# Matmuls without a use ahead of a feed-forward and inside two turns of windowed attention

## The diff under test

Ahead of FF0's first transposition TensorE makes 14 matmuls of 512 columns from the constant headsel into PSUM bank 0; nothing reads them, and the bank is written again by FF0's first up-projection. In WA's turns 0 and 1 the two matmuls of each top step are written three times, to the same place with the same operands (each with start=True), so 32 more matmuls a turn; only the last carries the semaphore.

```diff
@@ -826,6 +826,8 @@
         ROUNDS = [(c, gg) for c in range(NC) for gg in range(2)]
         U = 4
 
+        WARM_TOPS, WARM_PASSES = 3, 14
+
@@ -1061,7 +1063,7 @@
                     pe.wait_ge(top_taken, 2 * (k - 2))
                 else:
                     pe.wait_ge(cat_ready, len(EARLY_CATS))
-                for s in range(2):
+                for s in list(range(2)) * (WARM_TOPS if n < 2 else 1):
                     m = (c * QBANKS + u) * 2 + s
                     lo, cols = keys_of(m)
                     mm = pe.matmul(ps[:, k % 3, s * QWIN:s * QWIN + cols], q_apart[n % 2][:, 2 * u + s, :], kcat[:, g, lo:lo + cols],
@@ -1143,6 +1145,10 @@
                 mm.then_inc(wa_out_mm, 1)
             elif what == "turn":
                 bank_free(pe, step)
+                if step == ("turn", FF0, 0):
+                    for _ in range(WARM_PASSES):
+                        pe.matmul(ps[:, 0, :], headsel[:, 0, :], headsel[:, 0:4, :].rearrange("p f c -> p (f c)"),
+                                  start=True, stop=True)
                 turn_pe(pe, *step[1:])
```

## What the kernel has to compute

```python
x = L0_attn_inputs                                   # 8 x 1024 x 128, one batch element a core
x = x + _layernorm(_L0_attn_ref(_layernorm(x), ...)) # linear attention, 16 heads of 64, then gamma, beta
x = x + _layernorm(_L0_ffn_ref(_layernorm(x), ...))
x = x + _layernorm(_L1_attn_ref(_layernorm(x), ...)) # 16 heads of 8, 68 looks back by 0 to 192 tokens
x = x + _layernorm(_L1_ffn_ref(_layernorm(x), ...))

def _L0_ffn_ref(x, ...):                             # 128 -> 512 -> 512 -> 512 -> 128
    h = silu(_tlin(x, w1_w, w1_s)) * _tlin(x, w2_w, w2_s)
    h = gelu(_tlin(h, h1_w, h1_s)); h = gelu(_tlin(h, h2_w, h2_s))
    return _tlin(h, w3_w, w3_s)

def _L1_attn_ref(x, ...):                            # softmax over the valid offsets
    scores = einsum('bhnd,bhnod->bhno', q, K_all) * scale + pos_bias.T[None, :, None, :]
    scores = jnp.where(valid[None, None], scores, -jnp.inf)
    out = einsum('bhno,bhnod->bhnd', softmax(scores), V_all)
    return flat * sigmoid(x @ Wgate.T + bgate) @ Wout.T + bout
```

## Baseline

| | |
|---|---|
| median of 3 runs (lowest, highest) | 358.54 us (355.68, 359.31) |
| profiled execution | 358.57 us |
| span of the slowest core (core 4) in it | 356.8 us |
| spans of the 8 cores | 350.2 to 356.8 us |
| mean granted TensorE clock of the 8 cores | 0.908 (core 4) to 0.951 |
| TensorE, VectorE, ScalarE, GpSimd busy on core 4 | 84%, 56%, 44%, 29% |

### One profiled run, no edit

The page is one execution under the profiler, slowest core; times in us unless marked ns, Lnnn a source line. Parts: engine busy times, 40 slices in busy tenths (PEclk is TensorE's granted clock), DMA queues, the critical chain, the costliest instruction groups (busy, mean ns, idle before and its releaser), DMA issues.

```text
span 356.8 us, 5257 instructions; the slowest of 8 cores (350.2 to 356.8 us)
## 1 busy us (share of the span) xinstructions
PE 298.3 (84%) x1928; PEld 240.5 (67%) x1928; DVE 198.1 (56%) x665; ACT 156.3 (44%) x248; POOL 104.4 (29%) x99
## 2 busy tenths in 40 slices
PE   0699999987499699697694989999879898979991
PEld 0399877687377477485683877878758766757781
DVE  0820102479777737866845668787641106483865
ACT  2254344600157458442310754533325538645860
POOL 1377300222315102740436022412227200430331
PEclk9999999999579789988655899999989999989997
DMA  6799900000000000004304012731840000000001
GB/s 173 179 229 275 172 13 3 0 2 0 2 0 0 1 2 0 0 0 92 57 2 88 0 32 53 137 58 35 181 118 2 2 0 2 0 0 2 0 29 31
DMA packets 40178, 17.58 MB, mean 49 GB/s; under 512 B 28788, under 2 KB 37080, under 8 KB 40152
## 3 DMA queue, kind: packets, MB, share of 16 engines
q1 hardware_dynamic: 35656, 10.08, 14.1%
q0 software_dynamic: 4208, 6.51, 8.1%
q10 hardware_dynamic: 288, 0.65, 0.7%
HBM read 12.09 MB, written 0.55 MB: 35 GB/s over the span
## 4 chain that ended last, share of the span: by engine, by line
PE 54%; DVE 22%; POOL 10%; issue 6%; ACT 5%; DMA 2%; POOLq 0%; DVEq 0%
PE ps L1092 6%; PE ps L435 4%; PE ps L1118 4%; PE ps L91 4%; PE ps L92 3%; PE ps L1099 3%; PE ps L93 3%; POOL rstd L278 3%; DVE z L352 3%; DVE ps L1221 3%; POOL hid_lo L791 3%; DVE stats L259 3%; PE ps L1067 3%; PE ps L696 2%; PE ps L695 2%
## 5 line engine op out<-in xcount | busy, mean ns | idle before, releaser
L1171 ACT ACTIVATE prob<-ps 128x512 f32<-128x512 f32 (+2 forms) x64 | 35.7, 560 | 44.0 <-PE ps L1099 42.6
L695 PE MATMUL ps<-hid_hi,h 128*128 128x512 f32 x128 | 53.7, 419 | 1.4 <-POOL hid_lo L791 1.4
L278 POOL TENSOR_TENSOR rstd<-rstd,minus_half 128x4 f32<-128x4 f32 x18 | 18.7, 1038 | 117.0 <-DVE rstd L265 117.0
L696 PE MATMUL ps<-hid_lo,h 128*128 128x512 f32 x128 | 52.3, 409 | 0.0
L1221 DVE CUSTOM_DVE_ANT_0 ps<-ps,bias_q 128x224 f32<-128x224 f32 (+6 forms) x128 | 43.6, 397 | 11.7 <-PE ps L1067 11.4
L383 PE MATMUL ps<-ident,xn 128*128 128x128 f32 x32 | 8.9, 407 | 28.3 <-DVE xn L284 23.7
L1067 PE MATMUL ps<-kcat,q_apart 128*128 128x224 f32 (+6 forms) x128 | 28.0, 320 | 5.2 <-DMA q_apart<-qcat 3.0
L695 PEld LDWEIGHTS ps<-hid_hi,h 128*128 128x128 f32 x128 | 25.3, 197 | 9.9 <-POOL hid_lo L791 3.1
L757 ACT ACTIVATE hid_hi<-ps,ff_scale 128x512 fp32r<-128x512 f32 x32 | 22.3, 696 | 21.4 <-PE ps L696 21.4
L791 POOL TENSOR_TENSOR hid_lo<-gelu,hid_hi 128x512 fp32r<-128x512 f32 x16 | 20.2, 1293 | 38.6 <-ACT gelu L761 38.6
L1099 PEld LDWEIGHTS ps<-qcat,k_apart 128*128 128x128 f32 x152 | 26.9, 193 | 5.2
(11 more groups left out here) (161 smaller groups left out, 677.3 us busy)
## 6 DMA issues: line engine op xcount, KB each, us to landing
h<-in_L_h1t POOLq DMA_DIRECT2D x2, 1024.0 KB, 11.8
h<-in_L_h2t POOLq DMA_DIRECT2D x2, 1024.0 KB, 13.2
q_apart<-qcat SPq DMA_DIRECT2D x32, 64.0 KB, 2.2
k_apart<-kcat SPq DMA_DIRECT2D x16, 88.0 KB, 2.8
bias_k_lo_raw<-bias_by_distance SPq DMA_DIRECT2D x2, 512.0 KB, 17.3
k_apart<-kcat SPq DMA_DIRECT2D x16, 64.0 KB, 2.1
wk_raw<-in_L_WK ACTq DMA_DIRECT2D x1, 512.0 KB, 5.6
x<-in_x SPq DMA_DIRECT2D x2, 256.0 KB, 8.0
```

The source lines that it names most:

```text
L278: nc.gpsimd.tensor_tensor(rstd[:, cols], rstd[:, cols], minus_half[:, :], ALU.pow).then_inc(rstd_ready, 1)
L695: pe.matmul(ps[:, bank, :], w[:, k, o * P:(o + 1) * P], hid_hi[i][src][:, k, :], start=(k == 0), stop=False)
L696: return pe.matmul(ps[:, bank, :], w[:, k, o * P:(o + 1) * P], hid_lo[i][src][:, k, :], start=False, stop=(k == NB - 1))
L1171: nc.scalar.activation(prob[:, k % SLOTS, cols], ps[:, ring_bank(step), cols], ACT.Exp).then_inc(prob_ready, 1)
```

## Expected

The prediction took TensorE's low clock after pauses to lengthen the chain of waits: 358.5 - 1.3 (passes) - 1.0 (copies: 2.5 gained less 1.5) = 356.2 us, range 352.0 to 360.5.

## Measured

New time over old: 1.0069, so slower.

The kernel with the change takes 361.63 us (median of 17 runs, 359.93 the fastest) against 359.31 us (17 runs) for the kernel before, timed beside it: a ratio of 1.0069, with a 95% interval of 1.0045 to 1.0093. It is slower, by about 2.5 us. The ratio leaves out executions in which the cores of one die ran some per cent longer at a lower clock. The profiled execution took 361.52 us, and its cores' spans are 356.3 to 359.7 us.

What follows compares the result with a forecast made beforehand.

Steps and rivals of the forecast that it cites:

- the copies cost 1.5 us: Windowed attention's turns 0 and 1: tripled top matmuls, 2.7 us a turn at 2.4 GHz, 4.8 at 1.2, cost 1.5 us.
- The way that the prediction named for the other side: Both turns stay at 1.2 GHz, copies delay VectorE and the first feed-forward's last normalisation: 363 us; slower by over 1%: 0.16.
- a high clock between 171 and 187 us is worth 2.5 us: Windowed attention's projections and values: 4 to 5 us of TensorE at half speed on the chain; high clock gains about 2.5 us.
- the passes bring back the clock for the up-projections: 1.3 us: First feed-forward: transpositions end 0.4 us late, sixteen up-projection matmuls take 3.7 us instead of 6.3; net 1.3 us earlier.

## Review

### Why the prediction was wrong

**The main cause.** The kernel became slower because the copies in turn 0 held VectorE back. Written three times, the top matmuls of the windowed attention's first turn take TensorE longer than VectorE needs to reduce their results, and VectorE's list of steps leads straight from that turn into the first feed-forward's last normalisation, which is on the chain that sets the end. In the profiled execution VectorE's reductions of turn 0 end 3.1 us later after the windowed attention's first cast (21.43 us instead of 18.35, of which 2.7 us arise within the turn), the normalisation starts 3.1 us later, and the second half's cast comes 2.6 us later. The copies of turn 0 alone took 364.87 us (ratio to the kernel before 1.0101, 1.0036 to 1.0166); the copies of turn 1 alone 360.81 us (0.9971, 0.9937 to 1.0004); the 14 passes alone 361.42 us (0.9994, 0.9964 to 1.0024). So turn 0's copies make the loss and the two other parts don't.

**Most of their cost is the clock that they run at.** The turn begins behind a pause of 1.75 us of TensorE, and on nearly every core the clock falls to 1.2 GHz within 3 us of its first matmul. These times are from the traces of all eight kernels, each core by itself, from the turn's first matmul to the end of VectorE's last reduction, and beside them how long the clock was low on the way:

| top matmuls in turn 0 | clock high throughout | low for 3.4 us | low for 6.8 us |
|---|---|---|---|
| once | | 6.4 to 7.1 us | 7.2 |
| twice | 6.7 | 8.2 | 9.2 to 9.5 |
| three times | 7.9 | 9.5 | 11.1 to 11.2 |

Beside the 7.05 us of once, three copies cost 0.9 us at 2.4 GHz and two nothing; with part of the turn at 1.2 GHz three cost 2.5 to 4.1. Once is nearly indifferent to the clock, since VectorE sets the pace. With turn 0's copies and 8 more matmuls in the pause ahead of them, the clock stayed high on all cores, the 36 matmuls of the first six steps took 4.3 us instead of 5.6 to 7.5, and the kernel took 362.44 us (1.0049, 1.0023 to 1.0074). The turn began 1.2 us later in that run, 0.3 us of it by the filling itself and 0.9 us by queries that were ready later. The Trainium skill, "TensorE: Matmul & The Clock Gate", section "Wait — 56ns, not 53.3ns?", states 426.7 ns from start to start for 512 columns at the low clock and 215.7 ns at the high one. Here the distance is 0.43 us at 0.50, which agrees, and 0.23 us at 1.00, which is more; the measurement decides.

**The step "the copies cost 1.5 us".** This term was mis-sized: turn 0's time grew by 2.7 us in the mean of the cores (7.05 to 9.74). The prices in the prediction were right: 0.6 us for three pairs of 224 columns at the high clock, 0.7 us for VectorE's two reductions, 1.2 us at the low clock, where the traces show 1.28 us a step against 0.70. What was wrong was to price the term near the high clock, while the profile of before had the clock at 0.83 from 160 to 170 us with the fall inside this very turn on every core. It also left out the first step, whose extra copies alone keep VectorE waiting 0.4 us longer even at the high clock. The way that the prediction named for the other side, VectorE and the normalisation held back by copies at 1.2 GHz, is what happened, in turn 0 only and so for 361.6 us and not 363.

**The step "a high clock between 171 and 187 us is worth 2.5 us".** Between 171 and 187 us lie the last projections and the values of the windowed attention. The clock did come back there: from the normalisation's start to the second cast it was low for 6.8 us instead of 12.9 (8.8 with turn 1's copies alone, 15.9 to 19.8 in the runs without them). But that stretch takes 19.6 us where the clock is high at the value projections and 21.3 where it is low, so 1.7 us is all that it can give; before, only one core was at 21.3, the very core 4 whose rows the prediction had read, and three were at 19.7 already. The mean went from 20.3 to 19.8: 0.5 us. The rest of the stretch is VectorE and GpSimd, whose pieces of the chain last as long in both profiles, GpSimd's two of 3.1 us among them. Where there is a gain, it is at the value projections: on core 0 VectorE takes the values 12.4 us after the normalisation's start instead of 13.1, and from there to the cast it is 7.3 us both times. It also waits less for them, though the wait alone is no measure of the gain. Before, core 0 from 160 to 195 us (who waited for whom: us in total, times, longest):

```profile
DVE vhalf L1206 <- PE ps L93: 4.0, 1, 4.0
```

After, the same core and stretch; beside the shorter wait there stands a new one, for the copies, in six pieces:

```profile
DVE vhalf L1212 <- PE ps L93: 2.4, 1, 2.4
DVE ps L1227 <- PE ps L1069: 2.1, 6, 0.5
```

**The step "the passes bring back the clock for the up-projections: 1.3 us".** The value of it was right and the premise wrong. Where the clock is high, the stretch from the cast to the hidden layer's first matmul takes 6.1 us instead of 7.85, 1.7 us less, as the prediction had it, and the transpositions come no later. But on seven of the eight cores the 14 passes ran at 2.4 GHz already, ended about 1.5 us before the transpositions could start, and the clock fell behind them, just ahead of the up-projections or at their start (from 96.5 to 99.8 us, where it had fallen between 89.7 and 96.3). They put the fall off by some 5 us, into the work that they were to help. Only on core 4, where the clock had fallen before the passes, did it rise in time; that is the core whose rows the prediction had read. Its busy time and granted clock after the change:

```profile
90.00:95.00 5.00, 5.00 (x21) 3.87 (x20) 3.81 (x12) 0.00 (x0) 3.41 (x2) 0.76 0.00 0
95.00:100.00 5.00, 2.88 (x12) 1.89 (x12) 4.11 (x17) 3.37 (x5) 0.89 (x1) 1.00 0.00 0
```

In the mean 0.3 us came of it by the next cast; in the execution with the passes alone, where three cores kept the clock, it was about 0.8 us. With six more passes in the second pause, of 1.5 us, between the transpositions and the up-projections, all eight cores took 6.1 to 6.2 us, and the kernel took 360.32 us (0.9965, 0.9938 to 0.9993). Seven of these cores had their fall ahead of the passes, however, so that the last six keep the clock where the 14 alone lose it is seen on one core. The same page of the Trainium skill, in "HAM oscillation — how this bites in real kernels", describes matmuls that start at the low clock again behind each wait, there waits of 3 to 5 us for a DMA. Here the clock fell around shorter ones, of 1.5 to 1.8 us with short bursts between them, so the traces agree in what happens and not in the length of the waits; there the measurement decides.

**The sum again.** -0.3 for the passes, +2.7 for turn 0, -0.5 for the high clock behind it, against the forecast -1.3, +1.5 and -2.5: +1.9 us, and +0.4 us because turn 0 began later. These are means of the eight cores in two executions, in which the cores' spans grew by 4.1 us in the mean and the slowest's by 2.9, while the runs differ by 2.5. Over the 14 executions of the kernel after that took less than 365 us the cores' mean span is 357.0 us, in the profiled one 358.0, so it was a long one.

**What stays open.** Behind the second cast the profiled execution loses another 1.4 us in the mean of the cores. Half of it goes with a short fall of the clock near 265 us, which five cores have after and one before, and which costs 1.2 to 1.5 us. The other half goes with a fall near 320 us: from the second feed-forward's second cast to the end it takes 35.9 us without it, 36.9 where it lasts 3.4 us and 40.3 where it lasts 10.2; before, three cores had none and one the long one, after, one had none and two the long one, core 0 among them, the slowest. Such falls also differ between the experiments with no clear tie to the copies (near 265 us none with turn 0's copies alone and three cores with the passes alone; the long one near 320 us on two cores each), so whether they belong to the change isn't settled. Why the clock was low for 15.9 to 19.8 us of the stretch behind turn 0 in the experiments without turn 1's copies, where the kernel before had 12.9, isn't known either, since the kernel before was timed beside them but not traced. Nor is it settled what the 14 passes do to the low clock of the later turns.

### What to carry to other kernels

A matmul without a use is only free while the engine that takes the results stays the slower one, and that has to be priced at the low clock too when the burst follows a pause, because there it can run at the low clock itself, as here on seven of eight cores. Put such work where no other engine waits for what stands behind it, and fill the last pause ahead of the work that is to be fast; passes that end before it moved the fall of the clock into that work on seven of eight cores. A higher mean clock is no gain: here it rose from 0.934 to 0.944 while the time rose by 0.7%.

### What the runs showed of the hardware

Cores that run the same program side by side can differ in where the clock falls: with the top matmuls of turn 0 written twice, the turn took 6.7 us on one core and 9.2 on the next. So one core's profile of a stretch behind a pause is a sample; the eight cores side by side gave the table above from a handful of executions.

At a granted clock of 1.00 matmuls of 512 columns in fp32r started every 0.233 us, and at 0.50 every 0.427 us: halving the clock cost a factor of 1.83, not 2.

The granted clock also had a third value. In the traces of all six experiments, from two chips, all eight cores were at 0.81 for 11 to 24 us, most of it between 24 and 48 us, and matmuls of 512 columns started every 0.263 us. On core 0 with the passes alone the clock is 0.81 from 28 to 42 us; in the profile of the kernel before it is 1.00 there, and TensorE is busy for all of the 14 us in both. The piece of the linear attention behind its second cast took 74.3 to 75.1 us in the experiments instead of 72.4 to 72.6. So a difference of 2.5 us between two sets of runs of the same kernel can come from the clock of one stretch, and only times taken side by side on one chip give a ratio.
